# Layer norms applied on VectorE, and query and key norms by a square root on ScalarE with a Newton step

### Which function is being tuned?

```python
# layer 0
mod = silu(c) @ w_ada + b_ada              # shift, scale, gate, twice
h = layernorm(x) * (1 + scale_msa) + shift_msa
q, k, v = split(h @ w_qkv)                 # 16 heads of 32
x = x + gate_msa * (softmax(q k^T / sqrt(32)) v @ w_proj + b_proj)
h2 = layernorm(x) * (1 + scale_mlp) + shift_mlp
x = x + gate_mlp * (gelu(h2 @ w_fc1 + b_fc1) @ w_fc2 + b_fc2)
# layer 1
mod = c @ ada_w.T + ada_b
h = rmsnorm(x, norm1_w) * (1 + sc_msa) + sh_msa
q, k, v = split(h @ qkv_w.T)
q, k = rmsnorm(q, q_norm_w), rmsnorm(k, k_norm_w)   # over the 32 of each head
q, k = rope3d(q, k, positions)                      # first 30 of the 32
x = x + g_msa * (softmax(q k^T / sqrt(32)) v @ proj_w.T + proj_b)
h2 = rmsnorm(x, norm2_w) * (1 + sc_mlp) + sh_mlp
x = x + g_mlp * ((silu(h2 @ w1.T) * (h2 @ w3.T)) @ w2.T)
```

### What does the change do?

The layer norm's apply moves from ScalarE to VectorE for all four norm stages. For layer 0, VectorE subtracts the mean and multiplies by `rstd` in one instruction, and the step that adds epsilon to the variance goes to VectorE too. GpSimd keeps the power. For the query and key norms, GpSimd's power per tile is replaced by ScalarE's square root for two tiles at once, and by a reciprocal and a Newton step on VectorE. The tile (0, 1) of the queries and keys is rotated on GpSimd rather than on VectorE, and the steps around it are put in another order. The second rotation buffer is now a part of `full`.

```diff
-            s += Q(0, 0) + Q(0, 1) + [("rms", 0, 0), ("split", ("v", 1, 0), "parts", "dve")] + Q(0, 2)
-            s += [("rms", 0, 1), ("rope", 0, 0), ("rms", 0, 2)] + Q(0, 3) + [("rope", 0, 1), ("rms", 0, 3)] + Q(1, 0) + [("rope", 0, 2)]
-            s += [Q(1, t)[0] for t in range(1, TT)] + [("rope", 0, 3), ("rms", 1, 0), ("square", 1, 1)]
-            s += [q(0), k(0), ("stack", l, 0), ("rms", 1, 1), ("square", 1, 2), v(0), maximum(0, 0), v(1), ("rms", 1, 2),
-                  ("square", 1, 3), maximum(0, 1), ("rms", 1, 3), v(2), maximum(0, 2), q(1), k(1), maximum(0, 3),
+            s += Q(0, 0) + Q(0, 1) + [("rms", 0, 0), ("rms", 0, 1), ("root", 0, 0), ("inv", 0, 0), ("rope", 0, 0),
+                                      ("rope", 0, 1)]
+            s += Q(0, 2) + Q(0, 3) + [("rms", 0, 2), ("rms", 0, 3), ("root", 0, 1), ("inv", 0, 1),
+                                      ("rope", 0, 2), ("rope", 0, 3)]
+            s += Q(1, 0) + Q(1, 1) + [("rms", 1, 0), ("rms", 1, 1), ("root", 1, 0), ("split", ("v", 1, 0), "parts", "dve"),
+                                      ("inv", 1, 0)]
+            s += Q(1, 2) + [Q(1, 3)[0]]
+            s += [q(0), k(0), ("square", 1, 3), ("stack", l, 0), ("rms", 1, 2), v(0), maximum(0, 0), ("rms", 1, 3), v(1),
+                  ("root", 1, 1), maximum(0, 1), ("inv", 1, 1), v(2), maximum(0, 2), q(1), k(1), maximum(0, 3),
                   ("exp_table", l)]
...
-            return "pool" if half and t else "dve"
+            return "pool" if (half, t) in ((0, 1), (1, 1), (1, 2), (1, 3)) else "dve"
...
+                elif kind == "root":
+                    half, pair = step[1:]
+                    i = half * TT + 2 * pair
+                    act.wait_ge(*sum_ready.at((half, 2 * pair + 1)))
+                    act.activation(root[:, i:i + 2, :], ssum[:, i:i + 2, :], ACT.Sqrt, bias=eps[:]
+                                   ).then_inc(*root_ready.post((half, pair)))
...
-                    dve.bn_aggr(mv[:, t, :], stats[:, t, :]).then_inc(*variance_ready.post((s, t)))
+                    dve.bn_aggr(mv[:, t, :], stats[:, t, :])
+                    dve.drain()
+                    dve.tensor_scalar(mv[:, t, 1:2], mv[:, t, 1:2], EPS[0], None, ALU.add
+                                      ).then_inc(*variance_ready.post((s, t)))
+                elif kind == "apply":
+
+                    s, t = step[1:]
+                    dve.wait_ge(*rstd_ready.at((s, t)))
+                    if s < 2:
+                        ins = dve.tensor_scalar(xn[:, t, :], x[:, t, :], mv[:, t, 0:1], rstd[:, t:t + 1],
+                                                ALU.subtract, ALU.mult)
+                    else:
+                        ins = dve.tensor_scalar(xn[:, t, :], x[:, t, :], rstd[:, t:t + 1], None, ALU.mult)
+                    ins.then_inc(*xn_ready.post((s, t)))
...
+                elif kind == "inv":
+
+                    half, pair = step[1:]
+                    i = slice(half * TT + 2 * pair, half * TT + 2 * pair + 2)
+                    guess, error = root[:, i, :], sinv[:, i, :]
+                    dve.wait_ge(*root_ready.at((half, pair)))
+                    dve.reciprocal(guess, guess)
+                    dve.drain()
+                    dve.tensor_tensor(error, guess, guess, ALU.mult)
+                    dve.drain()
+                    dve.scalar_tensor_tensor(out=error, in0=ssum[:, i, :], scalar=EPS[1], in1=error,
+                                             op0=ALU.add, op1=ALU.mult)
+                    dve.drain()
+                    dve.tensor_scalar(error, error, -0.5, 1.5, ALU.mult, ALU.add)
+                    dve.drain()
+                    dve.tensor_tensor(sinv[:, i, :], guess, error, ALU.mult).then_inc(*inv_ready.post((half, pair)))
...
-                elif kind == "rms":
-                    half, t = step[1:]
-                    i = half * TT + t
-                    pool.wait_ge(*sum_ready.at((half, t)))
-                    inverse_root(sinv[:, i, :], ssum[:, i, :], EPS[1]).then_inc(*inv_ready.post((half, t)))
                 elif kind == "rope" and rope_engine(*step[1:]) == "pool":
                     half, t = step[1:]
 
-                    pool.wait_ge(*sum_ready.at((half, TT - 1)))
+                    if (half, t) == (0, 1):
+                        pool.wait_ge(*tables_ready.at("swap"))
+                    pool.wait_ge(*inv_ready.at((half, t // 2)))
+                    rope(pool, half, t, swapped_too).then_inc(*roped["pool"].post((half, t)))
                     pool.drain()
-                    rope(pool, half, t, row).then_inc(*roped["pool"].post((half, t)))
```

More of the change, by code:

```diff
@@ L282, in build_program @@
         ident, pick, ones = sb("ident", [P, P]), sb("pick", [P, P]), sb("ones", [P, HD])
-        minus_half = sb("minus_half", [P, HEADS])
+        minus_half, eps = sb("minus_half", [P, 1]), sb("eps", [P, 1])
         raw = sb("raw", [P, RAW, PIECE])
@@ L312, in build_program @@
         stats, mv = sb("stats", [P, TT, 6]), sb("mv", [P, TT, 2])
-        rstd, offset = sb("rstd", [P, TT]), sb("offset", [P, TT])
+        rstd = sb("rstd", [P, TT])
         row_max = sb("row_max", [P, 2, GH, TT])
@@ L322, in build_program @@
         ssum, sinv = sb("ssum", [P, 2 * TT, HEADS]), sb("sinv", [P, 2 * TT, HEADS])
-        swapped = sb("swapped", [P, N])
+        swapped, swapped_too = full[:, 0, :], full[:, 1, :]
+        root = sb("root", [P, 2 * TT, HEADS])
         psum = ctx.enter_context(nc.psum_tensor("psum", [P, 8, 512], F32))
@@ L361, in build_program @@
         x_done = {who: signal(f"x_done_{who}") for who in ("pool", "dve")}
+        root_ready = signal("root_ready")
         sum_ready, reduced, trig_ready = signal("sum_ready"), signal("reduced"), signal("trig_ready")
@@ L787, in _ @@
                                    ).then_inc(*x_squared.post((s, t)))
[L788 to L796, removed]
                 elif kind == "consts":
@@ L1032, in _ @@
                         dve.wait_ge(*tables_ready.at("swap"))
-                    dve.wait_ge(*inv_ready.at((half, t)))
+                    dve.drain()
                     rope(dve, half, t, swapped).then_inc(*roped["dve"].post((half, t)))
@@ L1102, in _ @@
         def _(pool):
[L1103 to L1106, removed]
             for step in steps:
@@ L1114, in _ @@
                     pool.memset(minus_half[:], -0.5)
+                    pool.memset(eps[:], EPS[1])
                     pool.drain()
@@ L1134, in _ @@
                         pool.wait_ge(*variance_ready.at((s, t)))
+                        raised = mv[:, t, 1:2]
                     else:
                         pool.wait_ge(*x_squared.at((s, t)))
[L1137 to L1140, removed]
+                        raised = rstd[:, t:t + 1]
+                        pool.tensor_scalar(raised, mv[:, t, 1:2], EPS[1], None, ALU.add)
                         pool.drain()
-                        ins = pool.tensor_tensor(offset[:, t:t + 1], offset[:, t:t + 1], rstd[:, t:t + 1], ALU.mult)
-                    ins.then_inc(*rstd_ready.post((s, t)))
+                    pool.tensor_tensor(rstd[:, t:t + 1], raised, minus_half[:], ALU.pow
+                                       ).then_inc(*rstd_ready.post((s, t)))
                 elif kind == "angles":
```

### What did one profiled run look like?

The page is one execution under the profiler, slowest core; times in us unless marked ns, Lnnn a source line. Parts: engine busy times, 40 slices in busy tenths (PEclk is TensorE's granted clock), DMA queues, the critical chain, the costliest instruction groups (busy, mean ns, idle before and its releaser), DMA issues.

```text
span 513.8 us, 6013 instructions; the slowest of 8 cores (494.4 to 513.8 us)
## 1 busy us (share of the span) xinstructions
PE 476.2 (93%) x2204; PEld 298.0 (58%) x2204; DVE 289.3 (56%) x345; ACT 206.0 (40%) x332; POOL 126.3 (25%) x134
## 2 busy tenths in 40 slices
PE   1699899999988999999899788999999989999996
PEld 0476653222555888888568563332226578888874
DVE  2558645868566936543267676776754466512324
ACT  2361155677327323522463334555562663202000
POOL 5430013022153300100349597044210200000000
PEclk9989899999998999999979875788888888899999
DMA  7859831455234382222332315067140424300002
GB/s 213 284 163 225 165 85 42 103 128 163 83 86 160 72 274 104 83 82 82 82 104 82 90 34 125 22 186 183 25 152 13 153 94 136 111 0 1 0 0 83
DMA packets 30759, 54.87 MB, mean 107 GB/s; under 512 B 3637, under 2 KB 4917, under 8 KB 30730
## 3 DMA queue, kind: packets, MB, share of 16 engines
q1 hardware_dynamic: 29722, 54.40, 38.0%
q10 hardware_dynamic: 1008, 0.08, 0.1%
HBM read 40.71 MB, written 1.05 MB: 81 GB/s over the span
## 4 chain that ended last, share of the span: by engine, by line
PE 70%; issue 12%; DVE 5%; POOL 4%; DMA 3%; POOLq 2%; ACT 2%; SPq 1%; DVEq 0%; ACTq 0%
PE psum L579 10%; PE psum L580 9%; PE psum L581 9%; PE psum L704 9%; PE psum L714 7%; PE psum L722 6%; PE psum L686 5%; PE psum L592 3%; PE psum L594 3%; PE psum L593 3%; DMA raw<-in_qk 3%; POOL sinv L1106 2%; PE psum L737 1%; POOLq L1105 1%; PE psum L739 1%
## 5 line engine op out<-in xcount | busy, mean ns | idle before, releaser
L892 ACT ACTIVATE probs<-psum 128x512 f32<-128x512 f32 x128 | 69.5, 596 | 53.2 <-PE psum L704 52.9
L1040 DVE TENSOR_REDUCE row_max<-psum 128x2 f32<-128x1024 f32 x64 | 76.3, 1217 | 25.8 <-PE psum L686 25.4
L579 PE MATMUL psum<-h_high,w_high 128*128 128x512 f32 (+1 forms) x184 | 76.5, 416 | 8.7 <-DVE h_low L1016 8.7
L580 PE MATMUL psum<-h_low,w_high 128*128 128x512 f32 (+1 forms) x184 | 75.1, 408 | 0.0
L581 PE MATMUL psum<-h_high,w_low 128*128 128x512 f32 (+1 forms) x184 | 74.9, 407 | 0.0
L704 PEld LDWEIGHTS psum<-stacks 98*128 98x128 f32 x128 | 21.6, 209 | 56.9 <-ACT probs L892 44.9
L704 PE MATMUL psum<-stacks 98*128 98x512 f32 x128 | 52.5, 492 | 0.0
L579 PEld LDWEIGHTS psum<-h_high,w_high 128*128 128x128 f32 (+1 forms) x184 | 36.4, 198 | 21.1 <-issue 11.4
L592 PE MATMUL psum<-stacks,qk 128*128 128x512 f32 (+1 forms) x108 | 42.7, 395 | 0.2 <-DVE stacks L435 0.2
L594 PE MATMUL psum<-stacks,qk 128*128 128x512 f32 (+1 forms) x108 | 42.5, 393 | 0.0
L593 PE MATMUL psum<-stacks,qk 128*128 128x512 f32 (+1 forms) x108 | 42.5, 393 | 0.0
(11 more groups left out here) (131 smaller groups left out, 721.3 us busy)
## 6 DMA issues: line engine op xcount, KB each, us to landing
raw<-in_mod SPq DMA_DIRECT2D x12, 1024.0 KB, 6.5
stacks<-qk SPq DMA_DIRECT2D x96, 128.0 KB, 2.4
raw<-in_a SPq DMA_DIRECT2D x6, 1024.0 KB, 7.0
raw<-in_down SPq DMA_DIRECT2D x6, 1024.0 KB, 7.2
raw<-in_qk SPq DMA_DIRECT2D x4, 1024.0 KB, 11.4
raw<-in_v SPq DMA_DIRECT2D x2, 1024.0 KB, 7.1
raw<-in_proj SPq DMA_DIRECT2D x2, 1024.0 KB, 8.2
raw<-in_g SPq DMA_DIRECT2D x2, 1024.0 KB, 6.5
```

Source lines behind the costliest of these rows:

```text
L579: pe.matmul(target, sh, mh, start=(i == 0), stop=False)
L580: pe.matmul(target, sh, ml, start=False, stop=False)
L892: act.activation(probs[:, kt % 2, h, :], bank[4 + h % 2], ACT.Exp, scale=SCALE).then_inc(*exped.post((l, g, kt, h)))
L1040: dve.tensor_reduce(row_max[:, g % 2, heads, qt], psum[:, heads, :], AX.X, ALU.max).then_inc(*max_read.post((l, g, qt, pair)))
```

### How fast was the old version?

| What | Value |
|---|---|
| Time, median of 3 runs | 515.16 us (504.96 to 515.54) |
| Profiled execution, span | 513.8 us on the slowest core (494.4 to 513.8 us over the 8 cores) |
| TensorE matmul busy | 476.2 us (93%) |
| VectorE busy | 289.3 us (56%) |
| ScalarE busy | 206.0 us (40%) |
| GpSimd busy | 126.3 us (25%) |
| Chain that ended last | PE 70%, issue 12%, DVE 5%, POOL 4%, DMA 3% |
| TensorE's waits for a rotated tile | 3.6 us, once |
| TensorE's waits for row maxima, 240 to 312 us | 3.1 us, 4 times |

### What happened to the run time?

The kernel now needs 4.8% more time.

The kernel after takes 527.78 us (median; 526.5 to 540.88), the kernel before 515.32 us (504.96 to 522.62). The ratio is 1.048, with a 95% interval of 1.0429 to 1.0532: slower.

What follows compares the result with a forecast made beforehand. TensorE bounds the kernel (93% busy); other engines count only where it waits, at the norms. 515.2 - 1.2 - 0.9 + 1.2 gives 514.3, stated as 514.0; the range is mostly the earlier spread, 504.96 to 515.54.

Steps and rivals of the forecast that it cites:

- The third norm: First of the second layer's two norms: the apply on VectorE was to save about 0.4 us.
- The estimate of 0.35 us: VectorE's SBUF-to-SBUF apply of one input, about 0.35 us, estimated from its cast of 2048 elements in 1.23 us.
- The second norm: Second layer norm, where GpSimd paces the tiles: about 1.2 us back, with VectorE's queue some 0.9 us longer.
- The fourth norm: Second of the second layer's two norms: the change was to save about 0.5 us.
- the first norm: First layer norm: nothing saved, since qk weights arrive only at 19.28 us.
- The last query rotation: Query norm stage on VectorE: the last rotation ends about 284.7 us, 1.2 us earlier, without GpSimd's powers.
- The table load: Query and key roots: one table load of 1.3 us in the predicted timeline.
- the five small operations: Query and key roots: five small operations of 1.2 us in the predicted timeline of VectorE's rows.
- this collision: GpSimd's rotation runs beside VectorE's; where both add in SBUF, VectorE's 0.69 us had become 1.32 us.
- The first value product: Behind the 2.28 us value-weight subtraction: start moves from 287.87 to about 289 us, losing about 1.2 us.
- its unlikely case: Strongest way to slower: rotations block each other, ScalarE waits, following products run at half clock; some 10 us, 526 us.

### Why was the prediction wrong?

The prediction was 514.0 us, no change within 2%. The kernel takes 527.8 us against 515.3, and the ratio is 1.048. An undisturbed core, the lower quartile of the spans of all cores in all executions, went from 495.5 to 505.3 us.

**The main cause.** Two parts of the change, each put alone on the kernel before, cost an undisturbed core 5.3 us (the norms) and 5.8 us (the roots). First, the norm's apply was put on VectorE, where its last tile at the third norm runs beside GpSimd's 3.51 us write of ones. The instruction then takes 3.85 us instead of 0.48. With only a wait added, so that GpSimd writes after the last apply, an undisturbed core fell from 505.3 to 500.8 us. Second, the roots' work was moved from GpSimd, which did it beside the rotations, to VectorE, which does the rotations itself. The root method alone, on the kernel before, took an undisturbed core from 495.4 to 501.2 us. In that run VectorE's five small operations stand ahead of every rotation, 1.3 to 1.6 us each time, and TensorE's wait for the last rotated tile grew from 3.6 to 7.0 us. In the full change, with pairs of tiles and a rotation on GpSimd, the query and key part costs 4.5 us (505.3 less the 500.8 of the norm part alone).

**The third norm: forecast 0.4 us gained; measured 5 to 6 us lost.** This step missed altogether. I priced the apply by a short estimate from a cast, and did not ask what GpSimd does at that moment. The estimate of 0.35 us was low but not wrong in kind: 0.48 us. Its neighbour was missed. The lost time is 4.4 us up to the norm's end and, on most cores, 0.7 to 1.8 us behind it, where TensorE resumes at half clock (0.63 us for a matmul that takes 0.39 us at full clock). With the norm part alone and GpSimd's write held back until the last apply, the loss of 5.3 us shrank to 1.7 us. The Trainium skill, "SBUF — State Buffer", section "Who interferes with whom", says that copies, casts and `tensor_scalar` on VectorE can take the port pair shared with GpSimd, and that one of the two engines then waits for the other's whole instruction. The trace agrees: the apply ended 0.28 us after the write.

**The second norm: forecast 1.2 us gained; measured 0.4 us gained on two cores and about 0.5 us lost on the other six.** The chain on GpSimd did shorten, and on core 5 the last apply ended about 2 us after its statistics instead of 3.7. But there TensorE's own row products (until 154.27 us) and its transposes behind them (until 156.17 us) end last. And VectorE's queue grew: from the second tile's update to the fourth's it took 4.16 us instead of 3.68. On the six cores TensorE's sums of rows took 1.71 us instead of about 1.0, and VectorE waited 1.1 us for them ahead of the last statistics. So the shorter chain was real and the gain was not. The fourth norm gained at most 0.4 us of the 0.5 forecast. At the first norm no gain was forecast, and none shows: the first scaled row starts at 24.1 to 26.2 us before and at 24.0 to 26.6 us after.

**The last query rotation: forecast to end 1.2 us earlier; measured 1.1 us later.** Counted from the first query tile it ended at 23.4 us on core 5 (23.4 to 23.7 by core) instead of 22.4. The table load (forecast 1.3 us, measured 1.28) and the five small operations (1.2 and 1.4) were priced about rightly. The first rotation was not: beside GpSimd's it takes 5.85 us instead of 3.1. The prediction had named this collision, with an update that GpSimd's stretched from 0.69 to 1.32 us, and then left it out of the sum. The same section of the Trainium skill says that a VectorE instruction with two inputs in SBUF contends with a GpSimd instruction that reads SBUF, not with one that only writes. The trace agrees: on core 4 of the kernel before, a subtraction that began at 258.33 us took its usual 0.68 us, though GpSimd's write of ones ran until 258.65 us.

**The first value product: forecast 1.2 us later; measured about 4.** It started 27.8 to 28.1 us after the first query tile instead of 23.5 to 24.2. The mechanism was named rightly, VectorE's in-order queue with a 2.28 us subtraction at its end. It was mis-sized. But it wasn't what set the total either: moved early, the subtraction gave back 0.5 us, as the copy of a key tile ended last instead. That is what the sum left out: ScalarE's copies stand behind squares that wait for VectorE's sums, and the copy of the first transposes came 3.9 us later. With the copies moved ahead of the squares too, that copy came 2.8 us earlier, but only 0.8 us came back in all. Sums and Newton steps then stood among the row maxima, and the later steps took as much longer.

**The clock.** The prediction kept blocked rotations and the lower clock for its unlikely case, with 526 us. That this lies near the time measured is partly luck: the rotations did block each other, but about half the loss arose at the third norm, which the case did not contain, and the query and key part cost 4.5 us and not some 10. Either kernel has cores with a higher and cores with a lower clock. In 25 us where the scores begin it was 0.80 on three cores and 0.61 to 0.66 on five before, and 0.80 on four, 0.75 on one and about 0.60 on three after. So this stretch does not explain the loss, but it makes it larger on some cores: from the first query tile to the fourth norm the change cost 4.1 us on cores with the higher clock and 7.2 us on those with the lower. And a small delay can come dear. Rotating GpSimd's query tile on VectorE again moved the copy of the first transposes by only 0.6 us, yet an undisturbed core by 5.4 us to 510.7, with seven of eight cores at 0.61.

What stays open: the full change exceeds the norm part alone by 4.5 us, less than the 5.8 us of the roots alone, and no run separates what pairs, order and GpSimd's rotation each contribute to that difference. What sets a core's clock in that stretch is open too. And the slowest core lost more than an undisturbed one, 12.5 us by the medians and 4.8% by the ratio; no cause of that excess was tested.

### What carries over to other kernels?

Before work moves to an engine, look at what its neighbour on the same SBUF access does at that very time, not only at how long the work takes alone: a 3.5 us write that disturbed nobody became a wait of 3.3 us. A slow operation on an idle engine, such as a 3 us power beside a 3.1 us rotation, may be cheaper than five fast ones on the engine that paces the stage. And where TensorE waits in short succession, read the stage on every core, since one kernel can have cores with a higher and a lower clock there, and price each added wait with the half-clock matmuls behind it.

### What did the runs show of the hardware?

- A `tensor_scalar` from SBUF to SBUF of 128x512 in float32 took 0.48 us on VectorE alone and 3.85 us beside a GpSimd memset of 3.51 us. Its recorded start was 0.06 us ahead of the memset's, and still it was the one that waited.
- Two rotations side by side slowed both engines: VectorE's from 3.1 to 5.85 us, and GpSimd's first operation from 1.05 to 1.55 us. Even 128x32 operations of 0.19 us with two inputs in SBUF grew to 1.24 and 1.12 us: each ended 0.05 us after the GpSimd instruction that was running, while a sum over 128x512 in SBUF, with a single input, took its 0.69 us beside GpSimd's rotation (279.42 us, after).
- GpSimd's power on 128x16 ran for about 3 us beside VectorE's 0.69 us operations on SBUF and left them at 0.69 to 0.72 us.
- The square root's table load took 1.28 us once, and squares and copies after it needed no other load until that for the exponentials, 38 us later.
